# Moving VectorE's waits for its own routing results in a transformer layer with a mixture of experts

## The diff under test

`settled()` leaves `step` and stands behind each `yield`, at the head of the next routing operation, so that whatever the surrounding loop issues comes between a routing operation and the wait for it. `ctx_norm` is cut in two: the reciprocal goes ahead of the slot's maximum and the product behind it. In the expert blocks with b > 1, one routing operation is issued between `y_out`'s two additions and one between `split`'s copy and its subtraction, and what is left of the block's share follows at the end. The number of routing operations in each block stays as it was.

```diff
-            def ctx_norm(b):
+            def ctx_rden(b):
                 dve.wait_ge(ctt_done, b + 1)
                 src = bank[6][:, :].rearrange("p (t h r) -> p t h r", t=2, r=16)
+                if b:
+                    dve.wait_ge(cn_ready, b)
                 V.reciprocal(rden, src[:, :, :, DH]).then_inc(den_ready, 1)
+
+            def ctx_norm(b):
+                src = bank[6][:, :].rearrange("p (t h r) -> p t h r", t=2, r=16)
                 dve.wait_ge(den_ready, b + 1)
...
             def step(ins):
                 own(ins)
-                settled()
...
                     step(V.tensor_reduce(m, by_tile(src), AX.X, ALU.max))
                     yield
+                    settled()
                     step(V.tensor_tensor(by_tile(key_), by_tile(src), over_e(m), ALU.is_equal))
                     yield
+                    settled()
...
                 for c in range(16):
+                    if b > 0 and c == 5:
+                        ctx_rden(b - 1)
                     if 16 * b + c + LEAD < 16 * NB:
                         max_chunk(16 * b + c + LEAD)
+                    if b > 0 and c == 5:
+                        ctx_norm(b - 1)
                     if stats_at(b) is not None and c < 8:
                         stat5(stats_at(b), c)
...
-                    if b > 0 and c == 5:
-                        ctx_norm(b - 1)
...
-            def split(b, q):
+            def split(b, q, between=lambda: None):
                 dve.wait_ge(gelu_done, b + 1)
                 used(dve, down_done, b - 3)
                 V.tensor_copy(GH[q][:, 2 * BS:], G32[q % 2][:, 2 * BS:]).then_inc(gh_own, 1)
+                between()
                 dve.wait_ge(gh_act, b + 1)
                 dve.wait_ge(gh_own, b + 1)
                 V.tensor_tensor(GL[q], G32[q % 2], GH[q], ALU.subtract).then_inc(gl_ready, 1)
...
                 V.tensor_tensor(YB[s], parts[:, :, 1, :], bias, ALU.add).then_inc(y_own, 1)
+                between()
                 dve.wait_ge(y_own, b + 1)
                 V.tensor_tensor(YB[s], parts[:, :, 0, :], YB[s], ALU.add).then_inc(yb_ready, 1)
...
             for b in range(-2, 16):
+                left = [{1: 2, 5: 5, 6: 0}.get(b, 3) if 1 <= b < 13 else 0]
+
+                def routing():
+                    if left[0]:
+                        left[0] -= 1
+                        next(rest)
+
                 if b >= 1:
-                    y_out(b - 1, (b - 1) % 2, e)
+                    y_out(b - 1, (b - 1) % 2, e, routing if b > 1 else lambda: None)
                 if b >= 0:
                     e = expert_of(b)
-                split(b + 2, (b + 2) % 4)
+                split(b + 2, (b + 2) % 4, routing if b > 1 else lambda: None)
...
-                for _ in range({1: 2, 5: 5, 6: 0}.get(b, 3) if 1 <= b < 13 else 0):
-                    next(rest)
+                while left[0]:
+                    routing()
```

More of the change, by code:

```diff
@@ L1228, in route @@
                 yield
+                settled()
                 step(V.tensor_tensor(cum_, cum_, ohs, ALU.subtract))
                 yield
+                settled()
                 dve.wait_ge(cnt_sum, part + 1)
                 V.tensor_copy(cnts, sums).then_inc(cnt_read, 1)
+                yield
                 dve.wait_ge(cnt_read, part + 1)
-                yield
                 number, before = cnts[:, 0:NE], cnts[:, NE:2 * NE]
@@ L1375, in expert_of, with y_out @@
                 return dve.value_load(blke[0:1, bass.ds(b, 1)], min_val=0, max_val=NE - 1)
-            def y_out(b, s, e=None):
+            def y_out(b, s, e=None, between=lambda: None):
                 if e is None:
```

## What the kernel has to compute

```python
# x: (32 sequences, 256 tokens, 128)
x = x + minGRU(layernorm(x))            # gates, scan along each sequence, output projection
y = layernorm(x)
h = layernorm(y, ln1_g, ln1_b)
scores = einsum('bqhd,bkhd->bhqk', h @ Wq, h @ Wk) / sqrt(8)      # 16 heads of 8
ctx = softmax(scores) @ (h @ Wv)
y1 = y + ctx @ Wo
m = layernorm(y1, ln2_g, ln2_b)         # 8192 tokens
probs = softmax(m @ Wg)                 # 8 experts
wts, idx = top_k(probs, 2); wts /= sum(wts)
ye = gelu(m @ W1[e] + b1[e]) @ W2[e] + b2[e]      # F = 512
x = x + y1 + sum_k wts[k] * ye[idx[k]]
```

## The kernel as it stood

| what | before |
|---|---|
| time, median of 3 runs (lowest, highest) | 928.51 us (925.89, 945.03) |
| the profiled execution's own time; its span | 928.85 us; 927.1 us |
| busy over the span: TensorE, VectorE, ScalarE, GpSimd | 748.0, 798.7, 630.5, 523.6 us |
| mean granted TensorE clock | 0.937 |
| maxima (L1136), 512 of them | 328.7 us busy, 684 ns each, from 194.4 to 602.4 us |
| VectorE busy, 340 to 400 us (attention without routing) | 55.67 of 60.00 us |
| VectorE busy, 580 to 602 us (attention with the second route) | 21.17 of 22.00 us |
| TensorE busy, 760 to 840 us (expert blocks without routing) | 77.44 of 80.00 us |

### One profiled run, no edit

One profiled execution on the slowest core, in us unless ns is written; L12 is line 12 of the kernel. 1 busy time (PEld: TensorE's weight loads), 2 busy tenths in 40 slices (PEclk: granted clock), 3 DMA queues, 4 the chain that ended last, 5 costly groups with the idle time before them and its releaser, 6 DMA issues.

```text
span 927.1 us, 25391 instructions
## 1 busy us (share of the span) xinstructions
PE 748.0 (81%) x8206; PEld 458.3 (49%) x8206; DVE 798.7 (86%) x1727; ACT 630.5 (68%) x1270; POOL 523.6 (56%) x665
## 2 busy tenths in 40 slices
PE   3688786678999999897889999798779899999500
PEld 2445454423444544353344444356658788888400
DVE  7789989888999999999999997966888888888893
ACT  6655548836888888886678887677557677778400
POOL 9800159900227472725248885457757557777775
PEclk9999989977999999998999998899999999999855
DMA  8750005321212221211021221013445456567453
GB/s 213 252 221 1 1 2 187 138 98 40 60 59 59 59 59 51 63 37 36 19 62 60 76 65 40 1 48 81 115 107 146 110 123 143 140 146 144 119 157 97
DMA packets 130458, 84.23 MB, mean 91 GB/s; under 512 B 53398, under 2 KB 115994, under 8 KB 130346
## 3 DMA queue, kind: packets, MB, share of 16 engines
q1 hardware_dynamic: 122154, 65.93, 25.1%
q0 software_dynamic: 8192, 16.79, 7.0%
HBM read 30.77 MB, written 41.42 MB: 78 GB/s over the span
## 4 chain that ended last, share of the span: by engine, by line
PE 41%; POOL 20%; DVE 18%; issue 12%; ACT 5%; DVEq 1%; DMA 0%; POOLq 0%; ACTq 0%; SPq 0%
PE bank L1466 38%; POOL HT L769 7%; POOL Z L769 7%; DVE arena L1136 5%; POOL xh L513 3%; POOL rr L509 2%; ACT arena L868 2%; DVE arena L1067 2%; PE bank L1661 2%; DVE QK L1372 1%; DVE mom L1167 1%; PE bank L1668 1%; ACT arena L777 1%; DVE QK L1369 1%; DVE Z L1051 1%
## 5 line engine op out<-in xcount | busy, mean ns | idle before, releaser
L1136 DVE TENSOR_REDUCE arena<-bank 128x2 f32<-128x512 f32 x512 | 328.7, 684 | 28.1 <-PE bank L1466 21.7
L868 ACT ACTIVATE arena<-bank 128x512 f32<-128x512 f32 x512 | 283.8, 595 | 91.0 <-PE bank L1466 87.4
L1466 PE MATMUL bank<-w2p,QK 128*128 x1248 | 202.5, 248 | 1.9 <-DVE arena L1386 1.9
L1466 PE MATMUL bank<-QK 31*128 31x256 f16 (+1 forms) x2100 | 174.8, 282 | 32.2 <-DVE arena L1136 18.1
L702 POOL DMA_INDIRECT expert_in<-HT,idx x128 | 129.5, 1012 | 66.9 <-issue 30.6
L1466 PE MATMUL bank<-wst,w1h 128*128 128x256 f16 x624 | 157.9, 276 | 11.5 <-DVE arena L1386 7.3
L928 ACT ACTIVATE arena<-bank,b1s 128x256 f32<-128x256 f32 x312 | 122.4, 475 | 52.5 <-PE bank L1466 48.4
L1466 PE MATMUL bank<-arena,VA 128*32 128x256 f32 x2048 | 143.4, 399 | 1.5 <-ACT arena L868 1.4
L1466 PEld LDWEIGHTS bank<-QK 31*128 31x128 f16 (+1 forms) x2100 | 58.0, 93 | 151.6 <-ACT arena L868 88.9
L1466 PEld LDWEIGHTS bank<-w2p,QK 128*128 128x128 f16 x1248 | 121.7, 98 | 13.4 <-issue 2.5
L1372 DVE TENSOR_TENSOR QK<-arena,QK 128x1024 f16<-128x1024 f32 x78 | 95.6, 1226 | 16.1 <-ACT QK L777 12.6
(11 more groups left out here) (172 smaller groups left out, 1142.0 us busy)
## 6 DMA issues: line engine op xcount, KB each, us to landing
QK<-qk_parts SPq DMA_DIRECT2D x96, 128.0 KB
expert_in<-arena SPq DMA_DIRECT2D x39, 256.0 KB, 3.5
expert_out<-arena SPq DMA_DIRECT2D x78, 128.0 KB
qk_parts<-arena SPq DMA_DIRECT2D x16, 512.0 KB, 2.9
X<-x SPq DMA_DIRECT2D x8, 512.0 KB, 6.2
wst<-w SPq DMA_DIRECT2D x16, 256.0 KB, 2.7
out<-arena SPq DMA_DIRECT2D x16, 256.0 KB, 2.7
expert_in<-HT,idx POOLq DMA_INDIRECT x128
```

What stands on the lines that cost most here:

```text
L868: nc.scalar.activation(PT[t % 8], bank[3 + t % 2][:, :], ACT.Exp, scale=DH ** -0.5)\
L1136: V.tensor_reduce(nmax[n % 2][:, :, 4 * j + g], bank[u % 3][:, :].rearrange("p (q t) -> p q t", q=2), AX.X, ALU.max, negate=True).then_inc ...
L1466: return nc.tensor.matmul(dst, lhsT, rhs, start=start, stop=stop)
```

## A guess before measuring

VectorE was taken to bound attention while routing runs and the first expert blocks. Terms of 6, 0.7, 3.4 and 2.7 us summed to about 13 us, less 1 us for other engines' limits: 916 us, range 909 to 924.

## Timing with the edit

Change in run time: -1.4%.

| what | before | after |
|---|---|---|
| median (lowest, highest), 4 runs each | 928.97 us (925.89, 945.03) | 918.11 us (916.71, 920.33) |
| ratio | | 0.9863, 95% interval 0.9824 to 0.9902 |
| the profiled execution's own time; its span | 928.85 us; 927.1 us | 918.24 us; 916.4 us |
| busy: TensorE, VectorE, ScalarE, GpSimd | 748.0, 798.7, 630.5, 523.6 us | 742.6, 789.8, 628.5, 526.1 us |

The kernel became faster by 1.4% by the ratio, within 2%. A ratio and its interval leave out the few executions in a slower state of the chip, such as the 945.03 us, and a median here takes them in. In a later set on another chip the changed kernel took 917.94 us against 929.09, ratio 0.9886 (0.9868 to 0.9905).

What follows compares the result with a forecast made beforehand.

Steps and rivals of the forecast that it cites:

- The price of one wait: Routing operations on VectorE: a wait behind one delays the next reduction by 0.19 us against 0.09, so about 0.10 us saved each.
- VectorE bounds attention while it routes: Attention where routing runs: VectorE sets the pace, busy 82.06 us in 85.00 while TensorE is busy 72.59.
- the 46 hidden waits of part 0: First route in attention: some 46 operations have a reduction to hide behind, at 0.10 us each, 4.6 us.
- the second route: Second route in attention: 14 operations have a reduction to hide behind, 1.4 us; after the last reduction it gains little.
- The expert blocks' own gain: Expert blocks 2 to 12: hidden routing waits give 3.4 us and filled gaps 2.7 us, 6.1 us forecast.
- three hidden waits: Expert blocks 2 to 12: about 33 routing waits hidden behind other work, 3.4 us in all.
- the filled gaps: Expert blocks: gaps at copy to subtraction and the two additions filled, 0.2 to 0.3 us per block, 11 x 0.25 = 2.7 us.
- Nothing else bounds these blocks: First expert blocks: only VectorE limits them, TensorE being busy 33.33 of 40.00 us.
- The routes to slower: Two delays, in expert blocks and attention, with hidden waits worth nothing: 937 us; chance of slower by over 2%: 0.02.
- The earlier wait for the transposed context: Attention, slower case: this wait stalls the reductions, 0.2 us for each of 32 sequences.
- The later release of the output bank: Expert blocks, slower case: routing ahead of the second addition delays the bank TensorE waits for, 0.2 us for each of 11 blocks.

## Review

### Why the prediction was right in sum, and which step of it failed

The forecast was 916 us (909 to 924), within 2%; 918.11 us was measured. The outcome comes mainly from attention, where VectorE, which sets the pace while it routes, no longer waits for its own last result before the next reduction: a small routing operation costs it 0.07 us where it cost 0.19 us. With the change in attention alone the kernel took 921.22 us against 931.45 (ratio 0.9901), and with the change in the expert blocks alone 930.24 us, no measurable gain (1.0005, 0.9961 to 1.0048).

**The price of one wait was right.** The forecast took 0.10 us for a wait hidden behind other work. After the change a routing operation of 0.15 us costs VectorE 0.07 us from start to start, before it cost 0.19 us. A larger one, of 192 columns, cost 0.39 us with the wait (450.19 to 450.58) and 0.27 us without it (446.35 to 446.62). The Trainium skill, "VectorE: DVE Perf Modes", section "The DRAIN you can't avoid", measured eight chained copies and found that "the semaphore costs nothing extra here". This trace, of other operations, shows a cost: 0.12 us behind a small SBUF operation that an independent reduction from PSUM follows.

**That VectorE bounds attention while it routes was right; that the whole of attention's gain matched was partly luck.** The forecast was 6.7 us for attention, 4.6 us of it from the 46 hidden waits of part 0. The stretch that routes part 0, from sequence 15 to 21, took 85.92, 88.03, 88.22 and 88.15 us in four profiles of kernels with the old order, and 83.50, 83.27, 81.98 and 81.34 us in four with the new one (85.23 us with the context step alone). The means differ by 5.1 us. The granted clock differed too, 0.88 to 0.94 with the old order and 0.92 to 0.94 with the new. At the same clock of 0.94 it was 85.92 us against 81.34 to 83.27, 3.7 us in the mean. Between the two kernels' own profiles all of attention gained 7.2 us, but only 2.7 us of them here. Another 2.6 us came between sequence 21 and 27, where nothing is routed, at a clock of 1.00 for 0.96, and two kernels that route in the old order were as fast there. From sequence 27 to 31, where part 1 begins to be routed, it was 1.3 us (52.50 us for 53.80), again at a higher clock (1.00 for 0.94), so the 1.4 us forecast for the second route are neither confirmed nor refuted.

**A loss inside attention was overlooked.** In these profiles a small SBUF operation of VectorE stands still while GpSimd runs one of its two tensor operations of 2.1 to 2.4 us. The profile before has two such stalls of 2.08 and 2.29 us between 415 and 606 us; the profile after has four, of 1.87, 1.95, 1.99 and 2.27 us, since which operation meets which is a matter of timing. With GpSimd's operations cut into quarters there were none, and the median went from 917.94 to 912.86 us. The Trainium skill, "SBUF — State Buffer", section "SBUF: two separate sides", says that the pair of ports which the two engines share is an exclusive lock for certain VectorE operations, and that whichever engine starts first holds it for the whole instruction. The trace agrees with this: a cast of eight columns ended at 440.01 us, GpSimd's operation beside it at 439.99 us.

**The expert blocks' own gain was right in kind and too small.** Forecast were 6.1 us for blocks 2 to 12. From block 0 to block 11 the profile gained 8.2 us, a block being 0.7 to 0.8 us shorter. The forecast gave 0.3 us per block to three hidden waits and 0.25 us to the filled gaps. The first was too large: with the waits moved and the operations left at the block's end, blocks 2 to 11 took 33.00 us against 33.87, 0.1 us per block. The second, the placement, was too small: in block 10 three routing operations cost 0.26 us instead of 0.92, one of them 0.02 us between the split's copy and its subtraction (0.55 us for 0.53).

**The step that failed is "Nothing else bounds these blocks".** The forecast kept the blocks' 6.1 us to the end by it, and argued it from TensorE's busy time alone. GpSimd's 48 scatters of part 1, which carry the rows of the second group of tokens to their blocks, must be over before block 17 is loaded, and they end about 70 us after their routing: first scatter at 606.05 us, load of block 17 at 677.15 us (614.08 and 682.44 us before). In the kernel before the DMA queue reached that wait 1.7 us early. VectorE's slow blocks had hidden the scatter almost exactly. With faster blocks the queue waits 10.7 us, the store of block 10 stands behind it, and VectorE waits 6.8 us, at block 12, for the buffer of that output. Of a lead of 16.2 us at block 11, 10.5 us were left at block 12, and 8.6 us at block 16. So 7.6 us of the blocks' 8.2 us were given back, and 0.6 us were left. With two stores put ahead of the wait the stall moved to TensorE, which then waited 5.5 us for the rows of block 17, and the kernel took 916.01 us. So the missing rows are the limit, and the order of the queue only its first form.

**Why the number came out all the same.** This was luck in good part. The two profiles are 10.6 us apart at the last block, where 12 us had been forecast. Attention stands in them with 7.2 us for 6.7, of which 2.6 us come from the stretch without routing, and the expert blocks with 0.6 us for 6.1. The rest belongs to no part of the change: 0.9 us were there before sequence 0, and 1.9 us came between blocks 16 and 77, where the kernels are the same. A profile of the kernel before with only its context step cut in two had gained 4.2 us from block 24 to 77 in the same way. Attention's gain does stay, since it brings the routing of part 1 and with it the scatter forward, by 8.0 us (614.08 to 606.05). The sum was within 2 us of the measured time, but one of its two large terms was not kept.

**The routes to slower did not happen.** The earlier wait for the transposed context cost nothing: with the context step alone cut in two, attention ended at the same time (632.64 us for 632.62) and the kernel was not slower (ratio 0.9949, 0.9910 to 0.9988). The later release of the output bank did not lengthen the blocks, as blocks 2 to 11 went from 33.87 to 27.48 us.

**What stays open.** The gain of attention alone is 9 to 10 us by the times (921.22 us for 931.45) but 5.9 us in its profile, and what the difference is made of is not known. Delaying the scatter by 2.3 us made the kernel 2.2 us slower, but the blocks ahead of it were later as well in that profile. So the size of one microsecond of scatter in the end time isn't settled. A faster scatter, or more blocks ahead of part 1's, was not tried.

### What to carry to other kernels

A wait for an engine's own result belongs at its reader, with independent work between; the best place for small work is inside a wait that another dependency imposes anyway. Before a gain is booked in a stage, look for every wait there that is nearly zero (here 1.7 us in the DMA queue): it belongs to a chain that will take over as soon as the stage gets faster. In an in-order queue, what stands behind a long wait should not be what another engine needs next.

### What the runs showed of the hardware beyond what was expected

One engine can hold up another with which it shares no data: six small operations of VectorE on SBUF data, of 8 to 192 columns, took 1.87 to 2.29 us beside GpSimd's tensor operations of 2.14 to 2.37 us. A reduction that reads PSUM took its usual 0.68 us beside the same kind of operation (VectorE's from 447.96 us, GpSimd's from 447.94 to 450.31). With pieces of 0.6 to 0.7 us on GpSimd no such stall was left, and the median was about 5 us lower of 918.

The stall of 6.5 us on TensorE went with a loss of 7.6 us of lead between blocks 11 and 16. Windows of the changed kernel, ahead of it, behind it, and later:

```profile
651.00:674.00 23.00, 21.47 (x216) 17.78 (x214) 20.89 (x51) 16.80 (x39) 18.12 (x17) 1.00 0.43 112
681.00:693.00 12.00, 11.23 (x90) 9.38 (x91) 8.72 (x16) 4.51 (x11) 9.65 (x8) 0.73 0.60 143
693.00:703.00 10.00, 9.89 (x105) 8.67 (x104) 8.87 (x16) 8.26 (x20) 7.56 (x9) 1.00 0.58 142
```

After TensorE had stood still for 6.54 us its granted clock was 0.73 for the next 12 us, a mixture of its two levels (1.2 and 2.4 GHz), and it did 90 matmuls in 12 us where it then did 105 in 10 us. The lead fell by another 1.9 us between blocks 12 and 16. The lower clock and the loads that came late both lie there, and no run separates them.
